# First causal step by halves of the queries, its shift rows made without a DMA, and three smaller moves in the engines' orders

### Which function is being tuned?

```
x = x + attn_a(layernorm(x))     # causal, 16 heads of 8 channels
x = x + ffn(layernorm(x))        # int8-quantized rows, 128x128 weights
x = x + attn_b(layernorm(x))     # causal in windows of 128, 16 heads of 64, and the 32 tokens
                                 # with the highest score (top_k of h . scorer_w), norm weighted
x = x + ffn(layernorm(x))

att = where(causal, q @ k.T / sqrt(8), -inf); y = softmax(att) @ v
```

### What was edited?

- The first step's maxima are split by halves of the queries. As soon as the first four tiles of queries have theirs, 16 small transposes write the rows of the shift to partitions 96 to 98, ScalarE copies them into the stack there, and the 11 score units of the first 512 queries (and their four weighings) are put between the maxima of the second half. The contraction of this step is 99 rows instead of 75; rows 75 to 95 must hold zeros, which ScalarE writes at the start of the kernel (two fills of 32 partitions).
- The fillers (`keep_busy`) ahead of the first score, ahead of the transpose and among the later maxima are gone, and with them the DMA of the rows.
- The statistics of the second sequence are put between the operations of the first stacks; the exponential's table is loaded by an early trial; the weights' turn for the feed-forward block is put last of the projections; the third pieces of the second sequence's stacks are put later on GpSimd.
- The sizes of the first feed-forward block are computed in three pieces with other work in between, the turn of its normalised rows and the search are placed earlier (the search starts 3 us earlier in the plan).
- In the local steps the scores `s0` of the next window are placed ahead of the turn `p1`, with the copies and masks placed to match.

```diff
@@ orders
 def score_time(q, u):
+    if q == 0 and u < FIRST_SCORES:
+        return MAX_START + 16.0 + 0.5 * u
     return start_a(q) + STEP_A * SCORE_AT[u]
 def weigh_time(q, g):
+    if q == 0 and g < HALF:
+        return STEP_START - 4.5 + 1.5 * g
     return start_a(q) + STEP_A * WEIGH_AT[g]
-    "PE": [..., ("ht0", 69.0), ("ht1", 71.5), ("sc0", 74.0), ("sc1", 76.0)],
+    "PE": [..., ("ht0", 67.5), ("ht1", 69.5), ("sc0", 71.2), ("sc1", 72.8)],
-    "DVE": [... ("sz", 19.0)]
+    "DVE": [... ("sz", 19.0), ("sm", 20.1), ("sn", 21.2)]
-    items += [(start_a(STEPS_A - 1) + 1.0 + offset, "f", name, 0) for name, offset in PICKS_F[engine]]
+    items += [(start_a(STEPS_A - 1) - 2.0 + offset, "f", name, 0) for name, offset in PICKS_F[engine]]
-B_PE = [("pg", 0.0), ("p0", 0.45), ("p1", 0.95), ("s0", 1.5), ("s1", 2.5), ...
+B_PE = [("pg", 0.0), ("p0", 0.45), ("s0", 0.95), ("p1", 1.6), ("s1", 2.5), ...
@@ TensorE
+            def first_rows_of(half):
+                r = RING["half", (0, half)]
+                turn_free(r)
+                pe.wait_ge(neg_chain, 4 * half + 4)
+                for h in range(QUAD):
+                    for t in range(HALF):
+                        mm = pe.transpose(PS[FIRST_ROW:FIRST_ROW + PARTS, 2 * (r % 2) + h // 2, 0:BANK].bitcast(BF16)[:, BANK * (h % 2) + P * t:BANK * (h % 2) + P * (t + 1)],
+                                          nfirst[:, half, :, h, t], identb[:])
+                mm.then_inc(first_turned_rows, 1)
...
-                    if q == 0:
-                        pe.wait_ge(bank_taken[7], PROJECT_USES[7])
-                        keep_busy(6)
...
-                if q == 0:
+                if q == 0 and k < FIRST_HALF:
                     keep_busy(1, 2 * s)
...
+                rows = MROWS if q > 0 else FIRST_ROW + PARTS
-                if (q, u) == (0, 0):
-                    keep_busy(6).then_inc(kept_busy, 1)
-                if u == 0:
-                    pe.wait_ge(rows_loaded[q % 2], 48 * (q // 2 + 1))
+                if q == 0 and u in (0, FIRST_SCORES):
+                    pe.wait_ge(first_rows, 2 if u == 0 else 4)
@@ ScalarE
+            for stack in (qst[0], kst[0]):
+                act.activation(stack[64:FIRST_ROW].rearrange("p h s -> p (h s)").bitcast(F32).rearrange("p (a b) -> p a b", b=P),
+                               over(ident[64:FIRST_ROW, None], [FIRST_ROW - 64, QUAD * SEQ // 2 // P, P]), ACT.Copy, scale=0.0).then_inc(first_filled, 1)
...
+            def take_first_rows(half):
+                r = RING["half", (0, half)]
+                act.wait_ge(first_turned_rows, half + 1)
+                for two in range(2):
+                    act.activation(qst[0][FIRST_ROW:FIRST_ROW + PARTS, 2 * two:2 * two + 2, BANK * half:BANK * (half + 1)],
+                                   PS[FIRST_ROW:FIRST_ROW + PARTS, 2 * (r % 2) + two, :].bitcast(BF16).rearrange("p (h s) -> p h s", h=2),
+                                   ACT.Copy).then_inc(first_rows, 1)
@@ VectorE
-            chain(*[dve.bn_stats(raw[:, t], xs[:, 1, t]) for t in range(HALF)])
+            second_stats(range(2))
...
+                if k == 0:
+                    second_stats(range(2, 5))
+                else:
+                    chain(*[dve.bn_aggr(mv[:, 1, t], raw[:, t]) for t in range(TILES)])
+                    dve.tensor_scalar(root_t[:, 1], mv[:, 1, :, 1], 1e-5, None, ALU.add).then_inc(varied, 1)
+                rep_rests(k, k)
+                if k == 0:
+                    second_stats(range(5, TILES))
+                rep_rests(1 - k, k)
...
-            chain(*[dve.bn_stats(raw[:, t], xs[:, 1, t]) for t in range(HALF, TILES)])
-            chain(*[dve.bn_aggr(mv[:, 1, t], raw[:, t]) for t in range(TILES)])
-            dve.tensor_scalar(root_t[:, 1], mv[:, 1, :, 1], 1e-5, None, ALU.add).then_inc(varied, 1)
```

More of the change, by code:

```diff
@@ L26 @@
 MROWS = ROWS + PARTS
+FIRST_ROW = 96
 COPIES = PARTS * QUAD * HD_A
@@ L62 @@
 PROB_SLOTS = NU // 2
+FIRST_HALF = [t for t, *_ in MAX_UNITS].index(TILES // 2)
+FIRST_SCORES = [PROB_GROUPS[g][0] for g, *_ in PROB_UNITS].index(1)
 STEP_A, STEP_B = 30.0, 16.5
@@ L125 @@
 FIRST_F = {
-    "PE": [("xt", 37.0), ("mu0", 40.0), ("mu1", 43.0), ("ht0", 69.0), ("ht1", 71.5), ("sc0", 74.0), ("sc1", 76.0)],
-    "DVE": [(f"ma{n}", 3.0 * n) for n in range(4)] + [("rq1", 11.0), ("hi0", 12.5), ("hi1", 14.0), ("lo0", 15.5), ("lo1", 17.0), ("sz", 19.0)]
+    "PE": [("xt", 37.0), ("mu0", 40.0), ("mu1", 43.0), ("ht0", 67.5), ("ht1", 69.5), ("sc0", 71.2), ("sc1", 72.8)],
+    "DVE": [(f"ma{n}", 3.0 * n) for n in range(4)] + [("rq1", 11.0), ("hi0", 12.5), ("hi1", 14.0), ("lo0", 15.5), ("lo1", 17.0), ("sz", 19.0), ("sm", 20.1), ("sn", 21.2)]
     + [(f"cp{n}", 24.0 + 2.5 * n) for n in range(4)] + [("rd0", 33.0), ("rd1", 34.5), ("ac00", 40.6), ("ac01", 40.61), ("ac10", 43.6), ("ac11", 43.61)]
-    + [(f"mb{n}", 48.5 + 2.0 * n) for n in range(4)] + [("rq2", 56.0), ("nb", 61.5), ("sv0", 74.6), ("sv1", 76.6)],
-    "ACT": [(f"za{n}", 21.0 + n) for n in range(TILES)] + [("xc", 37.5)] + [(f"hb{n}", 62.5 + 0.6 * n) for n in range(TILES)]
-    + [(f"xb{n}", 68.0 + 0.6 * n) for n in range(TILES)] + [("hc0", 69.6), ("hc1", 72.1)],
+    + [(f"mb{n}", 48.5 + 2.0 * n) for n in range(4)] + [("rq2", 56.0), ("nb", 61.5), ("sv0", 71.8), ("sv1", 73.4)],
+    "ACT": [(f"za{n}", 22.0 + n) for n in range(TILES)] + [("xc", 37.5)] + [(f"hb{n}", 62.5 + 0.6 * n) for n in range(TILES)]
+    + [(f"xb{n}", 68.3 + 0.7 * n) for n in range(TILES)] + [("hc0", 68.1), ("hc1", 70.1)],
     "POOL": [("n11", 12.0), ("n12", 13.5), ("n13", 15.0)] + [(f"bi{n}", 29.5 + 2.0 * n) for n in range(4)]
     + [("ad00", 42.0), ("ad01", 43.0), ("ad10", 45.0), ("ad11", 46.5), ("n21", 57.0), ("n22", 58.5), ("n23", 60.0)]
-    + [(f"hs{n}", 74.0 + 1.5 * n) for n in range(4)]}
+    + [(f"hs{n}", 72.0 + 1.3 * n) for n in range(4)]}
 PICKS_F = {
-    "PE": [("sp", 15.8), ("hg", 18.0), ("kg", 20.5), ("vg0", 21.5), ("vg1", 23.2)],
+    "PE": [("sp", 18.0), ("hg", 20.0), ("kg", 22.5), ("vg0", 23.5), ("vg1", 25.2)],
     "DVE": [(f"t{'mir'[n % 3]}{n // 3}", 1.3 * n) for n in range(11)]
-    + [("ix", 14.5), ("pk", 16.8), ("oh", 17.3), ("lt", 17.9), ("vm0", 22.6), ("vm1", 24.5)],
-    "ACT": [("hgc", 18.4), ("kgc", 20.9)],
-    "POOL": [("om", 2.0), ("kt0", 22.6), ("kt1", 32.0)]}
+    + [("ix", 14.5), ("pk", 18.6), ("oh", 19.0), ("lt", 19.6), ("vm0", 24.6), ("vm1", 26.5)],
+    "ACT": [("hgc", 20.4), ("kgc", 22.9)],
+    "POOL": [("om", 2.0), ("kt0", 24.0), ("kt1", 32.0)]}
 SECOND_F = {
@@ L246, in pe_order @@
     for q in range(STEPS_A):
-        items += [(max_time(q, k), "a", "max", (q, k)) for k in range(NM + 1)]
+        items += [(max_time(q, k), "a", "max", (q, k)) for k in range(NM + 1 if q else NM)]
         items += [(score_time(q, u), "a", "score", (q, u)) for u in range(NU)]
@@ L251, in pe_order @@
     items += [(MAX_START + offset, "p", name, k) for name, k, offset in FIRST_AT]
+    items += [(max_time(0, FIRST_HALF + 2) - 0.05, "a", "half", (0, 0)), (max_time(0, NM), "a", "half", (0, 1))]
     items += f_items("PE") + g_items(G_PE) + local_items(B_PE) + first_projections(0.0)
@@ L260, in dve_order @@
         items += [(max_time(q, k) + 0.6, "a", "max", (q, k)) for k in range(NM)]
-        items.append((max_time(q, NM - 1) + 0.65, "a", "parts", (q, 0)))
-        items.append((max_time(q, NM) + 0.6, "a", "rows", (q, 0)))
+        items.append((max_time(q, NM - 1) + 0.65, "a", "parts", (q, 1)))
+        if q > 0:
+            items.append((max_time(q, NM) + 0.6, "a", "rows", (q, 0)))
         items.append((gather_time(q) + 0.6, "a", "divide", (q, 0)))
-    items.append((STEP_START + 2.0, "a", "zero", (0, 0)))
+    items.append((max_time(0, FIRST_HALF - 1) + 0.65, "a", "parts", (0, 0)))
+    items.append((max_time(0, NM) + 0.3, "a", "zero", (0, 0)))
     return ordered(items + f_items("DVE") + g_items(G_DVE) + local_items(B_DVE) + [x for x in first_projections(0.9) if x[3] == 0])
@@ L273, in act_order @@
         items += [(copy_time(q, c), "a", "copy", (q, c)) for c in range(2)]
+    items.append((max_time(0, NM) + 0.5, "a", "half", (0, 1)))
     items.append((start_b(STEPS_B - 1) + 2.0, "g", "try", NL - 1))
@@ L285, in pool_order @@
     items.append((start_a(1), "a", "own", (0, 0)))
-    items += [(STEP_START + 5.0 + 6.0 * k + 3.0 * i, "a", "bias", (i, k)) for i in range(BATCH) for k in range(4)]
+    items += [(STEP_START + 9.0 + 7.0 * side, "a", "low", (side,)) for side in range(2)]
+    items += [(STEP_START + 12.0 + 6.0 * k + 3.0 * i, "a", "bias", (i, k)) for i in range(BATCH) for k in range(4)]
     g = [x for x in g_items(G_POOL) if x[2][0] != "n" or x[3] < NL - 1]
@@ L303 @@
         COUNT[_name, _at] = len(COUNT)
+        RING[_name, _at] = len(RING_KEYS)
+        RING_KEYS.append((_name, _at))
+    elif _name == "half":
         RING[_name, _at] = len(RING_KEYS)
@@ L455, in build @@
         nT = mem.new("nT", [QUAD * PARTS * TILES, 2, P], BF16)
+        nfirst = mem.new("nfirst", [P, 2, PARTS, QUAD, HALF], BF16)
```

(84 more changed lines are left out.)

23 lines of the change are left out of this document (9 added, 14 removed), and 4 rows, old and new, of the table F_SECOND.

### Where does the old version spend its time?

How to read it: one execution, slowest core, us unless ns; L and a number is a source line. 1 busy time by engine, 2 the same in 40 slices (tenths; PEclk the granted TensorE clock), 3 DMA queues, 4 the chain that set the end, 5 groups by cost and what they waited for, 6 DMA issues and landing times.

```text
span 612.4 us, 13347 instructions
## 1 busy us (share of the span) xinstructions
PE 561.5 (92%) x4840; PEld 349.3 (57%) x4840; DVE 442.9 (72%) x1263; ACT 406.0 (66%) x902; POOL 240.6 (39%) x470
## 2 busy tenths in 40 slices
PE   6898999999999898999988999999999999999973
PEld 2453434444444343423556777687778778777753
DVE  5777678788789988868477768469936667567565
ACT  4862567676667675798465677766567777677762
POOL 2253525132232443515021856874234353352422
PEclk8898699999999999999998999999999999999988
DMA  3340504154504140000000000000000000000000
GB/s 106 90 60 23 66 3 65 17 88 138 71 20 61 26 56 3 2 1 2 2 2 1 2 2 2 1 2 2 2 1 2 2 19 2 2 19 2 1 19 17
DMA packets 14565, 15.27 MB, mean 25 GB/s; under 512 B 2878, under 2 KB 10049, under 8 KB 14501
## 3 DMA queue, kind: packets, MB, share of 16 engines
q1 hardware_dynamic: 13951, 14.17, 12.4%
q10 hardware_dynamic: 550, 0.26, 0.2%
HBM read 3.67 MB, written 1.05 MB: 8 GB/s over the span
## 4 chain that ended last, share of the span: by engine, by line
PE 64%; DVE 18%; ACT 10%; issue 4%; POOL 3%; DMA 1%; POOLq 0%; DVEq 0%; ACTq 0%
PE PS L1652 9%; PE PS L1608 8%; PE PS L1631 7%; PE PS L1762 6%; DVE neg L953 5%; PE PS L1784 5%; PE PS L1799 4%; PE PS L1831 4%; PE PS L1758 4%; PE PS L1840 3%; PE PS L1822 2%; ACT pr L1471 2%; PE PS L1611 2%; ACT probs L1391 2%; DVE sums L1177 1%
## 5 line engine op out<-in xcount | busy, mean ns | idle before, releaser
L1391 ACT ACTIVATE probs<-PS 128x512 f32<-128x512 f32 (+1 forms) x304 | 156.7, 579 | 86.8 <-PE PS L1631 86.2
L953 DVE TENSOR_REDUCE neg<-PS 128x1 f32<-128x640 f32 (+7 forms) x176 | 174.1, 1025 | 39.0 <-PE PS L1611 38.1
L743 POOL TENSOR_SCALAR_AFFINE_SELECT probs<-probs 128x128 f32<-128x128 f32 (+2 forms) x176 | 60.2, 347 | 146.2 <-ACT probs L1391 141.1
L1471 ACT ACTIVATE pr<-pr,nmin 128x160 f32<-128x160 f32 x256 | 88.0, 419 | 25.7 <-DVE nmin L1165 25.7
L1608 PE MATMUL PS<-kst,qst 72*128 72x512 bf16 (+3 forms) x384 | 99.0, 336 | 6.5 <-DVE neg L953 4.8
L1631 PE MATMUL PS<-qst,kst 75*128 75x512 bf16 (+3 forms) x384 | 97.4, 334 | 3.0 <-ACT probs L1391 2.6
L1165 DVE CUSTOM_DVE_ANT_0 pr<-PS,masks 128x160 f32<-128x160 f32 x256 | 65.0, 319 | 24.9 <-PE PS L1784 24.6
L1652 PE MATMUL PS<-probs,va 128*9 128x512 f32 (+3 forms) x768 | 75.0, 492 | 2.9 <-ACT oT L1405 2.8
L1177 DVE TENSOR_REDUCE sums<-pr 128x6 f32<-128x960 f32 (+1 forms) x48 | 49.9, 1040 | 36.9 <-ACT pr L1471 36.1
L1608 PEld LDWEIGHTS PS<-kst,qst 72*128 72x128 bf16 x384 | 34.1, 100 | 52.3 <-DVE neg L953 25.1
L861 POOL TENSOR_TENSOR pr<-pr,inv 128x768 f32<-128x768 f32 (+1 forms) x42 | 56.5, 1344 | 0.0
(11 more groups left out here) (212 smaller groups left out, 849.9 us busy)
## 6 DMA issues: line engine op xcount, KB each, us to landing
qst<-parts SPq DMA_DIRECT2D x63, 64.0 KB
kst<-parts SPq DMA_DIRECT2D x63, 64.0 KB
out_dram<-xs SPq DMA_DIRECT2D x3, 256.0 KB, 2.2
qst<-partsr SPq DMA_DIRECT2D x6, 96.0 KB
kst<-partsr SPq DMA_DIRECT2D x6, 96.0 KB
xs<-in_L_attn_a_x_dram SPq DMA_DIRECT2D x2, 256.0 KB, 3.5
xs<-in_L_attn_a_x_dram SPq DMA_DIRECT2D x1, 512.0 KB, 6.1
wk<-in_L_attn_b_w_k_dram SPq DMA_DIRECT2D x1, 512.0 KB, 5.2
```

The lines of the kernel that those rows point to most:

```text
L953: dve.tensor_reduce(neg[:, q % 2, h0:h0 + nh, t], src, X, ALU.max, negate=True).then_inc(max_drained, 1)
L1391: act.activation(probs[:, at % PROB_SLOTS, 0:nh * wide], PS[:, SCORE_BANK[q, u], 0:nh * wide], ACT.Exp).then_inc(exped, 1)
L1471: ins = act.activation(pr[par][:, h], pr[par][:, h], ACT.Exp, bias=nmin[:, par, h:h + 1], scale=-1.0)
```

### How fast was the old version?

| what | value |
|---|---|
| median of the timed runs | 618.91 us |
| the profiled execution | 614.38 us, span 612.4 us |
| granted TensorE clock, mean | 0.973 |
| TensorE busy | 561.5 us, 92% |
| VectorE busy | 442.9 us, 72% |
| ScalarE busy | 406.0 us, 66% |
| GpSimd busy | 240.6 us, 39% |
| exponentials, 304 of them | 579 ns each |
| maxima, 176 reductions | 1,025 ns each |
| chain that ended last | TensorE 64%, VectorE 18%, ScalarE 10%, issue 4% |

### Did it help?

The edit hardly moved the run time (+0.5%).

The changed kernel takes 621.46 us (median of 10 runs, 620.13 to 622.97) and the kernel before 618.48 us (10 runs, 615.39 to 619.82). The ratio is 1.005, with a 95% interval of 1.0027 to 1.0074. The execution profiled after the change took 622.34 us, with a span of 620.6 us and a mean granted clock of 0.965. The one profiled before had 614.38 us and 0.973; it lies 4 us under its own median. So the two traces are 8 us apart where the kernels are 3 us apart.

What follows compares the result with a forecast made beforehand. It took VectorE's pace to bound the first causal step's maxima, followed by a split-to-exponential stretch with ScalarE idle 10.70 us. Its sum, 8 - 2 - 0.5 + 1 + 0.5 = 7 us off 618.91, gave 612.0 us, range 604.5 to 618.0.

Steps and rivals of the forecast that it cites:

- From the last maximum to the first score of the second half 4 to 5 us.: First causal step: without the DMA and filler, this stretch was to take 4 to 5 us in place of about 8.
- The 8 us that the prediction took off: First causal step: shorter stretch after the last maximum and less TensorE work behind it, counted 8 us off.
- four weighings "among the maxima": First causal step: up to four weighings, about 1 us each, done among the maxima, leaving TensorE less to do afterwards.
- 2 us for maxima held up: First causal step: 11 exponentials, four row copies and masks on ScalarE between 36 and 52 us delay maxima, 2 us lost.
- net 0.5 us lost: Kernel start: ScalarE's fills delay the first root about 3 us; moving the second sequence's statistics gives nearly all back.
- Sizes and search "1 us off": Sizes in three pieces and the earlier search let maxima in between short dependent operations: 1 us off.
- local steps "0.5 us": Turn in the local steps, where TensorE is busy 97.31 of 100 us: at most 1 us off, counted 0.5.
- The strongest way to the other side: Fills 4 us late, ScalarE limiting the maxima, TensorE at low clock without filler: ends at 621 us; slower given 0.06.

### Why was the prediction wrong?

The prediction was 612.0 us, with 604.5 to 618.0; it came out at 621.46 us, slower by 0.5%.

The main cause of the outcome is the order of TensorE's list in the first causal step: the change moved the first 11 of the 38 score units forward but left the other 27 at their old planned times, behind twelve maxima of the next step. Their rows were ready at 63.9 us and the first of them ran at 76.25 us; ScalarE stood nearly idle for 13 us, and TensorE's clock was at half from 75 to 85 us. With only these scores and the weighings after them spread over the step, the kernel took 615.9 us instead of 621.46: 5.6 us less, a ratio to the kernel before of 0.996 instead of 1.005. This is the wait and the low clock together; they were not separated. All of the start and the first causal step together cost 7.9 us, since the kernel before with only the later parts of the change (sizes in three pieces, the turn, scores and search moved, the swap in the local steps) took 613.61 us.

- **"From the last maximum to the first score of the second half 4 to 5 us."** This is the step that failed most. The rows did come 5.5 us after the last maximum (58.44 to 63.91 us), without the DMA. But a score does not run when its rows are ready; it runs when the list comes to it, and that took 17.8 us (58.44 to 76.25 us) where before it took about 8. The 8 us that the prediction took off became a loss. The prediction had read the work that goes away, and not what stands in the list ahead of what remains. It also took off TensorE's work for four weighings "among the maxima"; they ran behind the last maximum, from 61.4 us on, and VectorE was idle for 4.84 us meanwhile. (A step has 22 maxima, 176 in the eight steps, and not 23.)
- **"2 us for maxima held up" behind ScalarE.** The last maximum ended 6.1 us later than before (58.44 against 52.33 us), 2.2 us of it from the start and 3.9 us between the first and the last maximum, where the prediction had 2. Most of the 3.9 us is a cost that it had left out: the split of the first half's maxima, 0.85 us for the whole step before, took 2.6 us in the midst (35.12 to 37.73 us), and VectorE's next maxima stood behind it. The other 1.3 us are waiting. The eleven exponentials could not mix with the maxima at all, as ScalarE's projections are issued ahead of its sorted list: all eleven ran from 53.5 to 58.7 us, and TensorE's early scores waited for them.
- **The start, "net 0.5 us lost".** It was 2.2 us (first maximum at 26.59 instead of 24.36 us). The delay by the fills was sized well: they took 3.7 us and put the first root off by 2.8 us (8.46 against 5.62 us), where the prediction had about 3; some 12 us further along the chain it was 3.3 us (20.27 against 16.93 us). The relief was wrong, 1.1 us instead of some 2.5: VectorE had the second sequence's variances ready at 21.6 us, but ScalarE took their root only at 25.75 us, behind queries and casts, and VectorE's next maximum stood behind it.
- **Sizes and search "1 us off", local steps "0.5 us".** The direction was right and the size was not: together they took 4.4 us off (613.61 against 618.04 us, ratio 0.992). The swap of the local steps alone gave 618.92 against 619.69 us, a ratio of 1.001 with 0.997 to 1.005, so nothing that can be measured. The traces point to a stretch at the low clock that is avoided: with the sizes in one piece a trace shows 0.50 from 210 to 225 us and the next division at 220.30 us, with three pieces a clock of 1.00 and 215.39 us; the median of the runs' mean clocks rose from 0.968 to 0.979. That the sizes hold the gain is not shown, as the moved search and turn were not tried apart from them.
- **The strongest way to the other side, "621 us".** It named ScalarE as the limit among the maxima, late fills and a low clock without the filler. The number came true; of its causes the first two did in part. With the filler back among the later maxima the kernel took 619.8 us, 1.7 us less than 621.46 and with the clock still at 0.50 from 75 to 85 us, so the removal of these 16 matmuls was not the main cause. The twelve other filler matmuls were not put back.

The clock is what joins these. In the changed kernel TensorE first worked less than it could (4.05 and 3.85 of 5 us from 65 to 75 us) and then ran at half speed on the work that had been held back. With the weighings moved behind the next step's first maxima as well it worked 2.99 of 5 us from 60 to 65 us, and the clock was 0.50 from 65 to 70 us. Such a gap does not settle it: with the scores spread TensorE also worked 4.05 of 5 us from 65 to 70 us, and the clock was 1.00 from 70 to 90 us. The try with the weighings shows too that shortening VectorE's wait is not enough: VectorE went on 3.3 us earlier, and the kernel took 0.999 of the time before, where it took 0.996 with the scores spread alone (intervals 0.997 to 1.001 and 0.993 to 1.000). The Trainium skill, in "TensorE: Matmul & The Clock Gate", section "What's actually happening", says that "the default state is throttled, and activity releases the throttle". The falls behind gaps fit that. But TensorE was busy 4.92 and 5.00 of 5 us from 75 to 85 us, and 5.00 of 5 us from 210 to 225 us with the sizes in one piece, and the clock stayed at 0.50 all that time, so activity did not bring it back at once.

What stays open: the traces put the first step's cost at 8.7 us against the trace of the kernel before and at 11.5 us against the one with only the later parts (divisions at 108.81, 100.10 and 97.28 us), where the medians say 7.9 us. The two faster traces have the same code up to 190 us, and the 2.8 us between them are clock (0.73 and 0.95 from 60 to 80 us). The remaining 2.3 us of the loss, after the scores are spread, were not taken apart by a run. With the fills on GpSimd the kernel took 618.86 us, 2.6 us less than 621.46, but its first maximum came no earlier (26.91 us) and its first step closed at the same time (108.68 us), so this does not price the start.

### What carries over to other kernels?

When part of a stage is moved forward in a static order, move the rest as well, and read off what stands between the last instruction that makes its input and its own place in the list. Before counting on interleaving, check that every engine in the loop takes its work from the same order; one with a fixed prologue puts all of it in one block. Price the small operations that the move repeats, such as a second split, with what else runs beside them. A gap of a few us on TensorE can have two prices, the wait and half speed on what follows, and the second showed up in some executions only: compare medians and mean clocks of many runs, and not one trace with one trace.

### What did the runs show that was not expected?

The length of small VectorE operations depends on what GpSimd does. On [128 x 16] to [128 x 32] elements, a subtraction and a cast of the split took 0.19 and 0.18 us in the kernel before, and 1.08 and 1.07 us after the change, where GpSimd was subtracting the third pieces (this row is from GpSimd's timeline of the changed kernel):

```profile
33.00 4.50 POOL L739 TENSOR_TENSOR parts<-rest,parts 128x512 bf16<-128x512 f32 x4
```

A 128 x 4 tensor-scalar operation took 1.89 us beside a GpSimd fill of 1.80 us and 0.17 us without it. The subtraction and the cast ended at 36.42 and 37.53 us, each just behind the end of one of GpSimd's four pieces of 1.15 us. The maxima themselves, which read PSUM, kept their length (1,025 and 1,026 ns on average). The Trainium skill, in "SBUF — State Buffer", section "SBUF: two separate sides", says that VectorE and GpSimd share one pair of ports as an exclusive lock, which whichever starts first holds for its whole instruction; on VectorE's side it concerns instructions in a mode of two ports, or with two inputs in SBUF against a GpSimd instruction that reads SBUF. The subtraction, with two inputs in SBUF, agrees with that. The cast and the tensor-scalar operation have one input tensor; their times fit, but no row shows in which mode they ran. The kernel before had put the second sequence's third pieces on GpSimd behind the split by a wait, and its only split stood behind the first sequence's pieces (30.54 to 35.04 us). The change dropped that wait and put a first split in the midst, so this one met the first sequence's pieces. The second split met the second sequence's: its last subtraction took 1.08 us at 59.52 us, beside pieces that began at 59.43 us.

The other surprise is how much the time of the same code varies along with the clock. The kernel before ran from 613.98 to 622.05 us in 31 runs on one chip; its five runs with a mean clock of 0.974 or more had a median of 615.3 us, and its six with 0.964 or less one of 621.1 us.
